# The last row tile of a fused attention, layer-norm and linear kernel: other column pieces, other engines for its normalisation

## The edit

The last tile's FFN is cut into five pieces of 256, 256, 256, 128 and 128 columns; the fifth goes to PSUM bank 0. VectorE adds and takes statistics by these five pieces, and `bn_aggr` reads 30 values instead of 24. ScalarE still computes 1/std, and no longer normalises. VectorE normalises columns 640 to 1023 and then 0 to 255; GpSimd normalises columns 256 to 639. SyncE stores 640 to 1023 and then 256 to 639; ScalarE stores 0 to 255.

```diff
--- before.py
+++ after.py
@@ -31,7 +31,7 @@
 VACT = (18, 19, 22, 23, 24, 25, 26, 27, 30, 31)
 VDONE = [sum((w in VACT) == (u in VACT) for w in range(u + 1)) for u in range(32)]
 
-EBANK = (6, 4, 5, 7)
+EPIECE = ((6, 0, 256), (4, 256, 256), (5, 512, 256), (7, 768, 128), (0, 896, 128))
 VPREV = [max([p for p in range(u) if VBANK[p] == VBANK[u]], default=-1) for u in range(32)]
 
 
@@ -108,7 +108,7 @@
     LACC = at("LACC", 16, F32, region(64))
     LS = at("LS", 16, F32, region(64))
     RLH = at("RLH", 16, F32, region(64))
-    ST = at("ST", 24, F32, region(96))
+    ST = at("ST", 30, F32, region(128))
     SQ = at("SQ", D, BF16, region(D * 2))
     SY = at("SY", 32, F32, region(128))
     SZ = at("SZ", 32, F32, region(128))
@@ -215,10 +215,12 @@
             for k in range(NT - 4, NT - 1):
                 store(k)
 
-            for h, sl in enumerate((slice(512, 1024), slice(256, 512))):
-                sy.wait_ge(v_out, h + 1)
-                sy.dma_start(out_d[(NT - 1) * 128:NT * 128, sl],
-                             RING[NS - 1][:, sl]).then_inc(q_out[NS - 1], 16)
+            sy.wait_ge(v_out, 1)
+            sy.dma_start(out_d[(NT - 1) * 128:NT * 128, 640:1024],
+                         RING[NS - 1][:, 640:1024]).then_inc(q_out[NS - 1], 16)
+            sy.wait_ge(g_out, 3)
+            sy.dma_start(out_d[(NT - 1) * 128:NT * 128, 256:640],
+                         RING[NS - 1][:, 256:640]).then_inc(q_out[NS - 1], 16)
             for r in range(NS):
                 sy.wait_ge(q_out[r], 64 if r == NS - 1 else 32)
 
@@ -433,7 +435,7 @@
 
                 i = NT - 1
                 te.wait_ge(q_x1t[i % 2], 16 * (i // 2 + 1))
-                for q in range(4):
+                for q, (b, o, w) in enumerate(EPIECE):
                     if q == 0:
                         te.wait_ge(v_z, 2 * (i - 1) + 1)
                     elif q == 1:
@@ -441,9 +443,9 @@
                     elif q == 3:
                         te.wait_ge(v_z, 2 * (i - 1) + 2)
                     for c in range(ND):
-                        ins = te.matmul(bank(EBANK[q])[:, 0:256],
+                        ins = te.matmul(bank(b)[:, 0:w],
                                         X1T[i % 4][:, c * 128:(c + 1) * 128],
-                                        WEFF[:, c * D + q * 256:c * D + (q + 1) * 256],
+                                        WEFF[:, c * D + o:c * D + o + w],
                                         start=(c == 0), stop=(c == ND - 1))
                     ins.then_inc(t_ffn, 1)
 
@@ -570,20 +572,20 @@
             def z_end():
                 i = NT - 1
                 ve.wait_ge(g_yb, i + 1)
-                for q in range(4):
-                    sl = slice(q * 256, (q + 1) * 256)
+                for q, (b, o, w) in enumerate(EPIECE):
+                    sl = slice(o, o + w)
                     ve.wait_ge(t_ffn, 2 * i + q + 1)
                     ve.tensor_tensor(RING[i % NS][:, sl], RING[i % NS][:, sl],
-                                     bank(EBANK[q])[:, 0:256], OP.add)
+                                     bank(b)[:, 0:w], OP.add)
                     ve.drain()
                     ve.bn_stats(ST[:, 6 * q:6 * q + 6], RING[i % NS][:, sl])
                 ve.drain()
-                ve.bn_aggr(MV2[:, 0:2], ST[:, 0:24]).then_inc(v_ag2, 1)
+                ve.bn_aggr(MV2[:, 0:2], ST[:, 0:30]).then_inc(v_ag2, 1)
                 ve.drain()
                 ve.tensor_scalar_mul(MN2[:, i:i + 1], MV2[:, 0:1],
                                      -1.0).then_inc(v_mn2, 1)
                 ve.wait_ge(a_r2, i + 1)
-                for sl in (slice(512, 1024), slice(256, 512)):
+                for sl in (slice(640, 1024), slice(0, 256)):
                     ve.tensor_scalar(RING[i % NS][:, sl], RING[i % NS][:, sl],
                                      MV2[:, 0:1], R2[:, i:i + 1],
                                      OP.subtract, OP.mult).then_inc(v_out, 1)
@@ -706,7 +708,7 @@
                 ac.activation(NM2[:, i:i + 1], MN2[:, i:i + 1], AF.Copy,
                               scale=R2[:, i:i + 1]).then_inc(a_n2, 1)
 
-            def shift_end():
+            def root_end():
 
                 i = NT - 1
                 ac.wait_ge(v_ag2, 1)
@@ -715,13 +717,10 @@
                 ac.wait_ge(a_ln2, i + 1)
                 ac.activation(R2[:, i:i + 1], LN2[:, i:i + 1], AF.Exp,
                               scale=-0.5).then_inc(a_r2, 1)
-                ac.wait_ge(v_mn2, i + 1)
-                shift2(i)
 
             def norm2(i):
-                ac.wait_ge(a_n2, i + 1 if i < NT - 1 else NT - 2)
-                w = D if i < NT - 1 else 256
-                ac.activation(RING[i % NS][:, 0:w], RING[i % NS][:, 0:w], AF.Identity,
+                ac.wait_ge(a_n2, i + 1)
+                ac.activation(RING[i % NS][:, :], RING[i % NS][:, :], AF.Identity,
                               bias=NM2[:, i:i + 1], scale=R2[:, i:i + 1]).then_inc(a_out, 1)
 
             ac.wait_ge(q_xp[0], 16)
@@ -759,9 +758,8 @@
             norm2(NT - 4)
             for i in range(NT - 3, NT - 1):
                 rstd2(i)
-            shift_end()
-            norm2(NT - 1)
-            ac.wait_ge(a_out, NT - 2)
+            root_end()
+            ac.wait_ge(v_out, 2)
             ac.dma_start(out_d[(NT - 1) * 128:NT * 128, 0:256],
                          RING[NS - 1][:, 0:256]).then_inc(q_out[NS - 1], 16)
 
@@ -847,6 +845,12 @@
                 g.tensor_scalar(RING[i % NS][:, :], RING[i % NS][:, :], MN2[:, i:i + 1],
                                 R2[:, i:i + 1], OP.add, OP.mult).then_inc(g_out, 1)
 
+            i = NT - 1
+            g.wait_ge(v_mn2, i + 1)
+            g.wait_ge(a_r2, i + 1)
+            g.tensor_scalar(RING[i % NS][:, 256:640], RING[i % NS][:, 256:640], MN2[:, i:i + 1],
+                            R2[:, i:i + 1], OP.add, OP.mult).then_inc(g_out, 1)
+
     return nc
```

## The program it belongs to

```python
def attn(x):                       # weights w_q, w_k of 129 rows; k_0, v_0 are one extra key and value
    q, k, v = x @ w_q.T + b_q, x @ w_k.T + b_k, x @ w_v.T + b_v
    k, v = concat([k_0, k]), concat([v_0, v])
    return x + softmax(q @ k.T) @ v
def ffn(x):
    return x @ W.T + b + x @ (up_aux @ (lora_up @ (lora_down @ down_aux))).T
def layernorm(x):                  # over the 1024 columns, eps 1e-5
    return (x - mean(x)) / sqrt(var(x) + eps)
x = layernorm(x + attn(x))         # x: (8, 2048, 1024) f32
x = layernorm(x + ffn(x))
```

## The kernel as it stood

| what | value |
|---|---|
| median of 3 runs | 281.12 us |
| the profiled execution: its time, its span on the slowest core (core 6) | 280.4 us, 278.3 us |
| span of the 8 cores | 276.2 to 278.3 us |
| TensorE busy share | 95% |
| last FFN matmul of tile 15 ends (core 6) | 272.37 us |
| tile 15's four adds on VectorE start | 269.96, 270.80, 271.62, 272.47 us |
| last `bn_stats` (L579) starts, takes | 272.97 us, 0.43 us |
| `bn_aggr` (L581) starts, takes | 273.47 us, 0.27 us |
| first store of tile 15 issued by SyncE, last by ScalarE | 275.14 us, 275.57 us |
| the three stores of tile 15, issue to landing | 2.1, 2.3 and 2.4 us |
| L559, residual add with row sum, 512 columns, on VectorE | 692 ns |

### Profiler output for the unedited kernel

The page is one execution under the profiler, slowest core; times in us unless marked ns, Lnnn a source line. Parts: engine busy times, 40 slices in busy tenths (PEclk is TensorE's granted clock), DMA queues, the critical chain, the costliest instruction groups (busy, mean ns, idle before and its releaser), DMA issues.

```text
span 278.0 us, 4228 instructions; the slowest of 8 cores (276.2 to 278.3 us)
## 1 busy us (share of the span) xinstructions
PE 264.0 (95%) x1282; PEld 118.5 (43%) x1282; DVE 163.7 (59%) x284; ACT 150.1 (54%) x257; POOL 182.6 (66%) x134
## 2 busy tenths in 40 slices
PE   7769999999899999999999999999999999999991
PEld 2324444444343443444444444444444444444461
DVE  0003233037667788876967858778687686722454
ACT  3000001252434155787786877877878678774572
POOL 8997000015741307999999798797797977978551
PEclk9999999999999999999999999999999999999997
DMA  6999999999991333574596584675766864451145
GB/s 152 153 151 173 159 176 159 184 240 250 331 206 21 57 64 65 99 115 123 114 182 188 115 225 124 167 191 109 209 174 130 173 169 84 120 101 75 39 123 216
DMA packets 61269, 41.05 MB, mean 148 GB/s; under 512 B 52010, under 2 KB 52266, under 8 KB 61248
## 3 DMA queue, kind: packets, MB, share of 16 engines
q1 hardware_dynamic: 54640, 27.66, 42.8%
q0 software_dynamic: 6464, 13.00, 25.6%
q10 hardware_dynamic: 144, 0.13, 0.1%
HBM read 28.62 MB, written 8.39 MB: 133 GB/s over the span
## 4 chain that ended last, share of the span: by engine, by line
PE 81%; DVE 7%; DMA 5%; ACT 3%; issue 1%; POOL 1%; DVEq 0%; ACTq 0%; POOLq 0%
PE PB L414 37%; PE PB L427 19%; PE PB L256 13%; DMA WV<-wvP 5%; PE PB L377 5%; PE PB L246 3%; DVE PB L512 3%; PE PB L248 2%; DVE M L515 2%; ACT p L665 2%; PE PB L319 1%; POOL XT L773 1%; DVE ST L579 0%; DVE ring L576 0%; PE PB L388 0%
## 5 line engine op out<-in xcount | busy, mean ns | idle before, releaser
L414 PE MATMUL PB<-VH,pt 128*128 128x512 bf16 x512 | 113.3, 379 | 0.0
L414 PEld LDWEIGHTS PB<-VH,pt 128*128 128x128 bf16 x512 | 49.8, 98 | 60.6 <-issue 0.9
L256 PE MATMUL PB<-WV,XT 128*128 128x512 bf16 x256 | 57.1, 379 | 4.1 <-DMA WV<-wvP 2.5
L427 PE MATMUL PB<-WEFF,x1t 128*128 128x512 bf16 x240 | 53.9, 379 | 0.0
L665 ACT ACTIVATE p<-PB,NM 128x2048 bf16<-128x2048 f32 x16 | 31.5, 1969 | 23.2 <-DVE NM L519 23.2
L805 POOL TENSOR_TENSOR ring<-ring,BVB 128x1024 f32<-128x1024 f32 x16 | 37.6, 2351 | 4.3 <-DMA ring<-x 4.3
L512 DVE SCALAR_TENSOR_TENSOR PB<-KB,QC,PB 128x2048 f32<-128x2048 bf16 x16 | 37.6, 2349 | 4.6 <-PE PB L377 4.6
L817 POOL TENSOR_TENSOR ring<-ring,VT 128x1024 f32<-128x1024 f32 x16 | 37.7, 2354 | 3.3 <-POOL VT L813 3.3
L256 PEld LDWEIGHTS PB<-WV,XT 128*128 128x128 bf16 x256 | 24.4, 98 | 35.2 <-issue 6.9
L825 POOL TENSOR_TENSOR ring<-ring,BB 128x1024 f32<-128x1024 f32 x16 | 37.6, 2352 | 2.4
L822 POOL TENSOR_SCALAR ring<-ring,R,NM 128x1024 f32<-128x1024 f32 x16 | 19.1, 1196 | 30.1 <-ACT x1b L689 30.1
(11 more groups left out here) (83 smaller groups left out, 218.6 us busy)
## 6 DMA issues: line engine op xcount, KB each, us to landing
out<-ring SPq DMA_DIRECT2D x15, 512.0 KB, 2.8
ring<-x POOLq DMA_DIRECT2D x8, 512.0 KB, 52.5
ring<-x SPq DMA_DIRECT2D x8, 512.0 KB, 4.8
XT<-xP POOLq DMA_DIRECT2D x15, 256.0 KB, 27.2
WEFF<-WT POOLq DMA_DIRECT2D x8, 256.0 KB, 42.0
WV<-wvP POOLq DMA_DIRECT2D x7, 256.0 KB, 19.5
WQK<-wqkP POOLq DMA_DIRECT2D x2, 288.0 KB, 25.2
stg<-xP SPq DMA_DIRECT2D x1, 512.0 KB, 4.7
```

The costliest lines, as they stand in the source:

```text
L256: return te.matmul(bank(VBANK[u]), XT[:, o:o + 128], WV[:, (n * ND + c) * 512:(n * ND + c + 1) * 512], start=(c == 0), stop=(c == ND - 1))
L414: ins = te.matmul(bank(4 + n), PT[i % 4][:, c * 128:(c + 1) * 128], VH[:, c * D + n * 512:c * D + (n + 1) * 512], start=(c == 0), stop=(c ...
L427: ins = te.matmul(bank(6 + n), X1T[i % 4][:, c * 128:(c + 1) * 128], WEFF[:, c * D + n * 512:c * D + (n + 1) * 512], start=(c == 0), stop= ...
```

## Forecast, written ahead of the run

The prediction took tile 15's chain of VectorE adds and statistics, 1/std, normalisation and store to set the end. Head +0.3 to +0.4 us, tail -0.1 to 0.2, about +0.2: 281.3 us, range 280.3 to 282.1.

## On the chip

Slower: a run takes 0.83% more time than it did.

The changed kernel is slower: 283.55 us median of 7 runs (281.20 to 283.98) against 280.40 us of the kernel before (7 runs, 279.61 to 281.86). The ratio is 1.0083, 95% interval 1.0046 to 1.0119, or about 2.3 us (1.3 to 3.3).

What follows compares the result with a forecast made beforehand.

Steps and rivals of the forecast that it cites:

- The change acts only in the last 9 us, on the chain of adds, 1/std, normalisation and store.: Tile 15's tail: VectorE's adds and statistics, ScalarE's 1/std, a normalisation and a store set the end, not TensorE.
- The two short pieces make 1/std 0.3 to 0.4 us late.: Head of tile 15's chain: two 128-column pieces take VectorE about 1.14 us against 0.84, so 1/std comes later.
- The estimates of 0.27 and 0.29 us: VectorE on tile 15: estimated costs of an add and of the statistics over 128 columns.
- the pace of its weight loads: TensorE's two short pieces: if held to 98 ns weight loads, 1.6 us instead of 0.92, 1/std 0.35 to 0.4 later.
- The last issue comes 0.1 to 0.2 us nearer to 1/std.: Tail after 1/std: ScalarE's normalisation goes; VectorE takes about 0.9 us, GpSimd about 0.6; last store issued sooner after 1/std.
- Sum: +0.2 us.: Whole end chain: +0.3 to +0.4 at its head less 0.1 to 0.2 in its tail, under a tenth of a per cent.
- 281.3 us in all.: Whole kernel: predicted time, range 280.3 to 282.1 us, with chance 0.89 for within 0.5%.
- The strongest way to end slower: GpSimd can't run while VectorE normalises, and starts after it, 282.6 us.: Tile 15's normalisation: GpSimd waits for VectorE, last store issued 1.5 us later; slower by over 0.5% had chance 0.07.

## Afterwards

### Why the prediction was wrong

The main cause is GpSimd's closing drain. The program ends when all engines have met, and GpSimd gets there 3.84 us after its last instruction, in all 40 core traces of five kernels (the one before, the changed one and three variants). Before, that instruction was the normalisation of tile 14, and its drain ended some 0.9 us (core 6) ahead of the last store's landing, hidden. The change gives GpSimd 384 columns of tile 15, so its last instruction ends 5.75 us after tile 15's first add where it ended 3.42 us after it, and its drain ends 1.0 to 1.4 us, by core, after the last store has landed. From the first add to the end of the span the changed kernel takes 9.8 us on every core, where the kernel before took 8.3 to 8.4. One instruction that nobody waits for, added to the kernel before at the end of GpSimd's program, brought that stretch to 10.4 us, 2.0 to 2.1 more, and cost 0.86% of the time (0.59 to 1.14). The five pieces without GpSimd's part cost 0.08% (-0.26 to 0.43), and their stretch was 8.5 to 8.7 us. GpSimd's part with the four old pieces took 9.6 us, and its time was 0.32% longer (-0.07 to 0.70).

Step by step, counted from tile 15's first add:

- *The change acts only in the last 9 us, on the chain of adds, 1/std, normalisation and store.* True of what the change moves, but that chain doesn't set the end any more. This is the step that failed: the prediction took the landing of the last store for the end of the program, and put what the engines do to close it at nothing. With GpSimd given work there, that was 1.0 to 1.4 us past the last landing.
- *The two short pieces make 1/std 0.3 to 0.4 us late.* It came 0.26 us late. The estimates of 0.27 and 0.29 us for an add and a `bn_stats` over 128 columns were met (270 and 293 ns), and TensorE did not get stuck at the pace of its weight loads: five pieces took 3.68 us, four had taken 3.66.
- *The last issue comes 0.1 to 0.2 us nearer to 1/std.* Mis-sized: it came 0.1 us further from it (5.97 - 4.51 = 1.46 us from 1/std's start to the last issue, 1.36 before). VectorE's 256 columns took 680 ns and not 406, with GpSimd's slice beside them; GpSimd's own took 865 ns, and was not done 0.6 us after 1/std but 1.04. The Trainium skill, GPSIMD Engine Reference, section Specifications, lists GpSimd's SBUF interfaces as shared with VectorE, with contention when VectorE's instruction is in a 2-port perf mode or has two SBUF inputs. The trace agrees in part: GpSimd's 384 columns and VectorE's 256 were slower side by side than alone (660 to 670 and 406 ns), but VectorE's 384 columns, which had started 0.07 us ahead of GpSimd's, took the 480 ns that its other widths let expect. Which instruction held up which was not tested.
- *Sum: +0.2 us.* The stores are all in 8.2 to 8.6 us after the first add, by core, with 8.3 in the middle; before it was 8.0 to 8.2, with 8.1 in the middle. So the sum was about right for the chain that it summed, but in part by luck: the last issue was 0.36 us later, and on four of the eight cores the last store then landed 2.2 us after its issue, where it had taken 2.4 to 2.5 before. The program's end is 1.5 us later, and the difference is the drain.
- *281.3 us in all.* The base, 281.1 us from 3 runs, was itself 0.7 us over the 280.4 that 7 runs gave, which by chance brought the forecast nearer to the result and not farther.
- *The strongest way to end slower: GpSimd can't run while VectorE normalises, and starts after it, 282.6 us.* Not what happened. GpSimd started 0.07 us after VectorE and ran beside it; its price was neither in its start nor in its length but behind it.

The trace gives 1.5 us, the timing 2.3 (1.3 to 3.3), an interval that contains it. On the 280.40 us of the kernel before, 1.5 us would give 281.9, still inside the forecast's 280.3 to 282.1; that the median came out at 283.55 is more than the drain explains. The spans of the eight cores, which are on record for nearly every run, part the two. The middle of the eight (their median) isn't moved by single late cores. Medians of the runs of each kernel, in us (of the kernel before, the runs timed beside the variants):

| kernel | first add of tile 15 to the end (traces) | middle of the eight spans | slowest span above the middle |
|---|---|---|---|
| before | 8.3 to 8.4 | 276.9 | 1.1 |
| changed | 9.8 | 278.5 | 3.25 |
| the five pieces alone | 8.5 to 8.7 | 277.2 | 1.25 |
| GpSimd's part, four old pieces | 9.6 | 278.05 | 1.3 |
| idle GpSimd instruction added | 10.4 | 278.9 | 1.65 |

The middle core moves as the traces say, by 1.6 us for the change. The rest of the difference between the two medians, 3.15 us, goes with single late cores. In the profiled run of the changed kernel the slowest core was 2.1 us later than the slowest one of before already at its first softmax (72.6 against 70.5 us), in a stage where the two programs are the same; another core of the same run began it at 68.5 us. From there to tile 15's first add every core of all five traces took 199.4 to 199.5 us. So the late start lies outside the changed part, and since neither half of the change alone set the slowest core so far apart, it isn't shown that the change causes it.

Why the drain takes 3.84 us isn't settled: it was the same behind 1024 and behind 384 columns, beside VectorE or alone.

### What to carry to other kernels

An engine is not done with its last useful instruction: look in the trace at the instructions that close the program, and count for each engine when it gets there. Here GpSimd needs 3.84 us after its last instruction, so work given to it pays only if it ends that much ahead of the last store's landing; an idle engine near the end of a kernel isn't free. The chain of waits of busy instructions doesn't show this, and the distance between its end and the end of the span does.

### What the hardware showed that was not expected

- GpSimd's closing drain ended 3.84 us after its last instruction's end in every trace; VectorE's ended 0.05 us after its last instruction, and ScalarE's took 0.11 to 0.16 us.
- VectorE's normalisation of 256 columns took 680 ns with GpSimd working and 406 ns without; GpSimd's of 384 columns took 865 ns with VectorE working and 0.67 us without. VectorE's 384 columns just ahead of those 256, also with GpSimd working, took 480 ns, no more than its other widths let expect.
